# Second attention of a two-block network: position scores from half-width rotary operands, two matmuls at a time in two halves of the PE array

## Chip, cores and metric

One Trainium2 chip, one of its cores. The metric is the device time of one execution in microseconds; a kernel's figure is the median of its runs.

## What is computed

Two layers of a small transformer over x of shape 2 x 1024 x 256, each an attention and a feed-forward part. The change lies in the second layer's attention. There, for each of 16 tiles (128 queries of one of two batches), 16 heads and 77 keys:

```
qc     = q @ w_q_down                                  # 96 latent features per query
q_rope = rope(qc @ w_q_rope)                           # 64 features per head, rotated by the query's position
k_rope = rope(kv_c @ w_k_rope)                         # 64 features, shared by all heads
rope(x) = [x1*cos - x2*sin, x1*sin + x2*cos]           # x1, x2: the two halves of 32 features
scores = (q_nope . k_nope + q_rope . k_rope) * scale
attn   = softmax(where(good, scores, -inf));  out = attn @ v @ w_out
```

The kernel folds w_q_up with the keys (`an`) and w_out with the values (`vw`), so that one tile needs: the latent features `qc`, the content scores from `qc` and `an`, the position scores from rotated queries and rotated keys, a softmax over 8 + 8 heads, and the product with `vw`.

## The kernel before

The stages follow one another: first attention (tiles of 128 queries, about 20 to 145 us), set-up of the second attention's folded weights and the routing (to about 190 us), the expert layers (to about 325 us), the second attention (about 327 to 549 us), the last expert layer. All engines run programs written out by hand, in program order, and are tied together by counted semaphores; there is no planner. In the second attention `pipeline(body)` runs body n for n = -1 to 16; body n works on three tiles at once: n (weights transposed and applied), n+1 (scores and softmax) and n+2 (normalised, transposed, made into latents). A tile's scores are four groups g of four heads, in PSUM banks 0 to 3; groups 0 and 1 are half c = 0 of the softmax, groups 2 and 3 half c = 1.

PE, in the order of body n: `project(g)` (L1788) makes the unrotated rotary features of four heads in one of two PSUM areas, `ROPE[g % 2]`; `nope(g)` (L1794) adds the content scores in three products with split operands; `rope(g)` (L1801) adds the position scores: for each pair q of heads and each of two factors w (cosine, sine) one matmul that contracts all 128 rows of `rot[:, g, w, q]` with the block-diagonal keys `krbd[:, w, v]`. `transpose_weights(c)` (L1769 to L1772) transposes the weights of half c, `apply_weights(c)` (L1779) multiplies them with `vw` in 15 products, `transpose_tile` (L1745) and `latents` (L1751) belong to tile n+2. Each f32 matmul shows as two records. The order is: project 0; transposes of half 0; nope 0, project 1, nope 1, rope 0, project 2, rope 1, nope 2; transposes of half 1; project 3, nope 3, rope 2; transpose_tile; rope 3; apply 0; latents; apply 1.

VectorE (DVE): `rotate(g)` (L1257) multiplies the PSUM features by cosine and by sine in one instruction of 128 x 512 into `rot`; the sum or difference of the two products happens inside PE's accumulation. `mask(c)` (L1265, L1269) moves the scores to SBUF with the mask added and takes their maxima; `total(m, c)` (L1275, L1277) sums the exponentials and inverts the sum; `weights_lo(c)` (L1282 to L1286) makes the low part of the transposed weights; `normalise3` (L1220) prepares tile n+2; `tile_stats` (L1208, L1212) runs in bodies -1 to 2 only; then a statistic (L1321) and the residual addition (L1329), which waits for apply 1.

GpSimd (POOL): per body `norm(n, 1)`, `sub(n+1, 0)`, `norm(n+1, 0)`, `sub(n+1, 1)` (L578 and L582, each a pass over 128 x 616), the low part of the latents (L557), and one slice of the next stage's weights (L600). ScalarE (ACT): the high part of the transposed weights (L827 to L830), `exponentials(c)` (L834), the copies of tile n+2 (L809, L815, L816) and a weight slice (L855).

So one half c of the softmax goes: mask and maxima on DVE, `sub` on POOL, exponential on ACT, `total` on DVE, `norm` on POOL, transposes on PE.

Set-up: SP's queue loads `wr` (L430) with one DMA; PE waits for all these loads at L1571. POOL builds `krbd` (L521 to L531) from products held in the memory of `xn` and `xs`.

Of the kernel before, what the change touches and what calls it, by code (L numbers as in the profile page):

```python
# [5 lines left out]
P = 128  # L6
# [31 lines left out]
NP2 = H // 2  # L38
CW = 19
SCALE = float(np.float32(1.0) / np.float32(np.sqrt(np.float32(2 * RD))))  # L40
# [32 lines left out]
def build(nc, io):  # L73
# [7 lines left out]
    with ExitStack() as st:  # L81
# [79 lines left out]
        def sb(name, shape, dt=F32):  # L161
# [121 lines left out]
        qc_lo = sb("qc_lo", [DQ, 2, P], F32R)  # L283
        rot = sb("rot", [P, 4, 2, 2, P])
        pc = sb("pc", [P, 2, HC, LK])
# [53 lines left out]
            "const_hi const_lo vw_lo mask_ready lo_done qlo kvc_ps kvc_sb kn_ps kn_sb v_ps v_sb a_ps a_sb kr_ps kr_sb kr_mul vw_ps "  # L339
            "vw_sb zero rstd xn_ready xT_ps xT_sb qc_ps qc_sb rope_ps rot_ready s_ps mask_done max_done sub_done exp_done "  # L340
            "sum_done rsum_done norm_done pta_ps ptb_ps pta_ev ptb_ev out_ps x_ready stats").split()}
# [59 lines left out]
        def _(sp):  # L401
# [27 lines left out]
            half = RD // 2  # L429
            sp.dma_start(wr[:].rearrange("c q r -> c (q r)"), io["L1_xattn_w_q_rope"]).then_inc(c_w, 16)  # L430
            for a in range(2):
# [34 lines left out]
        def _(pool):  # L466
# [60 lines left out]
            for w, op in enumerate((ALU.add, ALU.subtract)):  # L527
                for a in range(2):
                    r = slice(RD * a, RD * a + RD)
                    nc.gpsimd.tensor_tensor(krbd[r, w, :, a, :], krp[w][r, 0], krp[w][r, 1], op).then_inc(sC["kr_mul"], 1)  # L530
                    pool.wait_ge(sC["kr_mul"], 6 + 2 * w + a)  # L531

# [40 lines left out]
            def body(i, u):  # L573
                n = 2 * i + u

                def norm(m, c):
                    wait(pool, sC["rsum_done"], 2 * m + c + 1)
                    nc.gpsimd.tensor_tensor(pc[:, c], pc[:, c], bcast(psm[:, c], 2, LK), ALU.mult).then_inc(sC["norm_done"], 1)  # L578

                def sub(m, c):  # L580
                    wait(pool, sC["max_done"], 2 * m + c + 1)
                    nc.gpsimd.tensor_tensor(pc[:, c], pc[:, c], bcast(pmax[:, c], 2, LK), ALU.subtract).then_inc(sC["sub_done"], 1)  # L582

                if live(i, u):
                    norm(n, 1)
                if live(i, u + 1):
                    sub(n + 1, 0)
                    norm(n + 1, 0)
                    sub(n + 1, 1)
                if live(i, u + 2):  # L590
                    latents_lo(i, u + 2)
                if n in STATS:
                    js = STATS[n]
                    deviations_of(n + 4, (every, slice(0, B), slice(js[0], js[-1] + 1)), 2 * n + 6)
                if isinstance(i, int) and n == NT - 1:
                    deviations(sD["aggr"], NT - 2, sD["rstd"], 0, (slice(0, 1), slice(1, TPB - 1)))
# [28 lines left out]
        def _(act):  # L625
# [195 lines left out]
            def body(i, u):  # L821
# [14 lines left out]
                if live(i, u):  # L836
                    weights(0)
                    weights(1)
                if live(i, u + 1):
                    exponentials(0)  # L840
                if live(i, u + 2):
                    evac_xT(i, u + 2)
                    evac_qc(i, u + 2)
# [52 lines left out]
        def _(dve):  # L896
# [353 lines left out]
            def body(i, u):  # L1250
                n = 2 * i + u

                def rotate(g):
                    b, j = tile_at(i, u + 1)
                    wait(dve, sC["rope_ps"], 4 * (n + 1) + g + 1)
                    wait(dve, sC["s_ps"], 2 * n + 1 + g // 2)
                    nc.vector.tensor_tensor(rot[:, g], bcast(ROPE[g % 2].rearrange("p (h q) -> p h q", h=2), 1, 2),  # L1257
                                            bcast(trig[:, :, bass.ds(P * j, P)], 2, 2), ALU.mult).then_inc(sC["rot_ready"], 1)

# [33 lines left out]
                if live(i, u):  # L1293
                    total(n, 1)
                if live(i, u + 2):
                    j2 = (n + 2) // 2
                    dve.wait_ge(sC["rstd"], 4 if j2 == 0 else 6 + 2 * max(g for g in STATS if STATS[g][0] <= j2) + 2)
                    normalise3(i, u + 2)
                if live(i, u + 1):
                    rotate(1)  # L1300
                if live(i, u):
                    weights_lo(0)
                if live(i, u + 1):
                    rotate(2)
                    mask(0)
                    rotate(3)
                if n in STATS:
# [3 lines left out]
                if live(i, u + 1):  # L1311
                    total(n + 1, 0)
                    if live(i, u - 1):
                        wait(dve, sC["x_ready"], n)
                    mask(1)
                if live(i, u - 1):
                    if not live(i, u + 1):
# [112 lines left out]
        def _(pe):  # L1430
# [309 lines left out]
            def transpose_tile(i, s):  # L1740
                m = 2 * i + s
                wait(pe, sC["xn_ready"], m + 1)
                wait(pe, sC["rot_ready"], 4 * m - 1)
                for k in range(DK):
# [15 lines left out]
            def body(i, u):  # L1760
# [22 lines left out]
                def project(g):  # L1783
                    wait(pe, sC["rot_ready"], 4 * (n + 1) + g - 1)
                    if g == 1:
# [11 lines left out]
                def rope(g):  # L1797
                    wait(pe, sC["rot_ready"], 4 * (n + 1) + g + 1)
                    for q in range(2):
                        for w in range(2):  # L1800
                            last = nc.tensor.matmul(ps[:, g, 2 * LK * q:2 * LK * (q + 1)], rot[:, g, w, q, :],  # L1801
                                                    krbd[:, w, v].rearrange("p a k -> p (a k)"),
                                                    start=False, stop=q == 1 and w == 1, skip_group_check=True)
                    if g % 2:
# [5 lines left out]
                if live(i, u):  # L1810
                    transpose_weights(0)
                if live(i, u + 1):
                    wait(pe, sC["qlo"], n + 2)
                    nope(0)
                    project(1)
                    nope(1)
                    rope(0)
                    project(2)
                    rope(1)
                    nope(2)  # L1820
                if live(i, u):
                    transpose_weights(1)
                if live(i, u + 1):
                    project(3)
                    nope(3)
                    rope(2)
                if live(i, u + 2):
                    transpose_tile(i, u + 2)
                if live(i, u + 1):
                    rope(3)  # L1830
                if live(i, u):
                    wait(pe, sC["x_ready"], n)
                    apply_weights(0)
                if live(i, u + 2):
                    latents(i, u + 2)
                if live(i, u):
                    last = apply_weights(1)
# [123 lines left out]
```

## Time and profile before

| | |
|---|---|
| runs | 665.61 us median of 3 (664.33 to 667.67) |
| profiled execution | 664.18 us; its span 662.4 us |
| mean granted TensorE clock | 0.947 |
| busy, share of the span | PE 94%, PE weight load 86%, DVE 74%, ACT 40%, POOL 35% |
| chain that ended last | PE 85%, DVE 6%, POOL 2%, ACT 0% |

The profiled execution took 1.8 us more than its span. "Busy" counts the time in which at least one instruction of the engine ran. On PE a weight load (PEld) and a matmul (PE) of different instructions overlap. A timeline line gives the start, the time from the first start to the last end, the engine, the source line and, in brackets, how long the engine had been idle and who ended that; instructions of one engine overlap a little, so what an instruction costs its engine is the distance to the next start, not its own length.

### The profile page before, as it was taken

What the parts mean: (1) busy time and instruction counts of PE and PEld (TensorE: products, weight loads), DVE (VectorE), ACT (ScalarE), POOL (GpSimd) and SP (SyncE); (2) the same over time, 40 slices, a digit from 0 to 9 for tenths busy, and PEclk for the clock granted to TensorE, in tenths of its full rate; (3) what the DMA queues carried; (4) which work ended last, traced back from release to release, by engine and by line L of the source; (5) the groups of instructions that cost most, each with busy time, mean ns of one, the idle gap of its engine ahead of it and who ended that gap; (6) DMA issues with size and microseconds to landing.
All of it is one profiled execution on the core that took longest, in us unless ns stands there. A gap on an engine that the chain in (4) does not pass through costs nothing.

```text
span 662.4 us, 12929 instructions
## 1 busy us (share of the span) xinstructions
PE 625.4 (94%) x4480; PEld 569.7 (86%) x4480; DVE 489.1 (74%) x1254; ACT 266.3 (40%) x789; POOL 231.0 (35%) x286
## 2 busy tenths in 40 slices
PE   7589999999979999999889999999999988999996
PEld 7478889867869999999689999999999976888885
DVE  4867777764744789985568978777877865888885
ACT  1246556556335766654113232323233222332322
POOL 0522121223532345430135554454345451221211
PEclk9689999998698999999789999999999987999999
DMA  8990000030021111111300000000000000000000
GB/s 234 348 248 4 1 1 2 1 125 20 0 88 49 49 49 49 41 44 19 125 1 1 1 1 1 1 1 2 1 1 1 1 1 0 18 25 25 17 26 24
DMA packets 24245, 27.30 MB, mean 41 GB/s; under 512 B 4851, under 2 KB 22325, under 8 KB 23925
## 3 DMA queue, kind: packets, MB, share of 16 engines
q1 hardware_dynamic: 20197, 19.26, 9.7%
q0 software_dynamic: 1872, 5.11, 2.9%
q10 hardware_dynamic: 2112, 2.10, 1.0%
q8 instruction: 37, 0.61, 0.4%
q14 instruction: 27, 0.22, 0.1%
HBM read 22.27 MB, written 4.19 MB: 40 GB/s over the span
## 4 chain that ended last, share of the span: by engine, by line
PE 85%; DVE 6%; issue 3%; DMA 3%; POOL 2%; ACT 0%; SPq 0%; POOLq 0%; ACTq 0%; DVEq 0%
PE ps L1871 12%; PE ps L1691 11%; PE ps L1801 10%; PE ps L1779 9%; PE ps L1513 5%; PE ps L1698 5%; PE ps L1788 4%; PE ps L1794 4%; PE ps L1554 2%; PE ps L1471 2%; PE ps L1646 2%; PE ps L1503 2%; PE ps L1769 2%; DMA x<-in_x 1%; PE ps L1679 1%
## 5 line engine op out<-in xcount | busy, mean ns | idle before, releaser
L1801 PE MATMUL ps<-krbd,rot 128*128 128x154 f32 x512 | 78.6, 297 | 0.0
L1691 PE MATMUL ps<-work,b 128*128 128x128 f32 x624 | 73.9, 279 | 0.2 <-issue 0.2
L1691 PEld LDWEIGHTS ps<-work,b 128*128 128x128 f32 x624 | 72.7, 196 | 0.5 <-ACT work L771 0.4
L1801 PEld LDWEIGHTS ps<-krbd,rot 128*128 128x128 f32 x512 | 71.9, 193 | 0.0
L548 POOL DMA_INDIRECT lg_all<-xn_dram,tok_i x39 | 39.5, 1014 | 68.3 <-PE ps L1679 52.7
L582 POOL TENSOR_TENSOR pc<-pc,pmax 128x616 f32<-128x616 f32 x32 | 38.9, 1217 | 59.8 <-DVE pmax L1269 59.8
L771 ACT ACTIVATE work<-ps,bst 128x128 f32<-128x128 f32 x156 | 48.9, 364 | 26.3 <-PE ps L1691 26.3
L578 POOL TENSOR_TENSOR pc<-pc,psm 128x616 f32<-128x616 f32 x32 | 39.8, 1245 | 43.5 <-DVE psm L1277 43.5
L1257 DVE TENSOR_TENSOR rot<-ps,trig 128x512 f32<-128x512 f32 x64 | 43.9, 685 | 6.9 <-PE ps L1788 6.6
L1779 PE MATMUL ps<-vw_hi,pcT_hi 128*128 128x256 f32 (+1 forms) x160 | 48.7, 305 | 0.0
L1779 PE MATMUL ps<-vw_hi,pcT_lo 128*128 128x256 f32 (+1 forms) x160 | 46.3, 290 | 0.0
L1779 PE MATMUL ps<-vw_lo,pcT_hi 128*128 128x256 f32 (+1 forms) x160 | 45.7, 285 | 0.0
L1871 PE MATMUL ps<-we_hi,xhi 128*128 128x512 f32 x128 | 43.3, 420 | 0.0
L834 ACT ACTIVATE pc<-pc 128x616 f32<-128x616 f32 x32 | 23.0, 717 | 50.1 <-POOL pc L582 50.1
L827 ACT ACTIVATE pcT_hi<-ps 128x384 fp32r<-128x384 f32 x32 | 15.7, 489 | 66.0 <-PE ps L1769 65.9
L1788 PE MATMUL ps<-qc,wr 96*128 96x128 f32 x256 | 40.6, 282 | 1.1 <-ACT qc_hi L816 1.1
L1871 PE MATMUL ps<-we_lo,xhi 128*128 128x512 f32 x128 | 40.1, 395 | 0.0
L1871 PE MATMUL ps<-we_hi,xlo 128*128 128x512 f32 x128 | 40.1, 395 | 0.0
L1698 PE MATMUL ps<-w,work 128*128 x156 | 39.8, 380 | 0.0
L1358 DVE SCALAR_TENSOR_TENSOR acc<-ps,gates,acc 128x256 f32<-128x256 f32 x80 | 38.3, 479 | 1.3
L610 POOL TENSOR_TENSOR xlo<-xnT,xhi 128x256 fp32r<-128x256 f32 x16 | 11.8, 735 | 74.0 <-ACT xhi L868 74.0
L1513 PEld LDWEIGHTS ps<-vbd,prT 128*128 128x128 f32 (+1 forms) x320 | 37.0, 192 | 0.5 <-DVE xs L1013 0.5
(267 smaller groups left out, 1607.2 us busy)
## 6 DMA issues: line engine op xcount, KB each, us to landing
w<-in_L_ffn_w SPq DMA_DIRECT2D x6, 1024.0 KB
x<-in_x ACTq DMA_DIRECT2D x4, 512.0 KB, 9.7
xn_dram<-xng SPq DMA_DIRECT2D x16, 128.0 KB, 1.8
we<-in_L_ffn_We SPq DMA_DIRECT2D x2, 1024.0 KB, 6.6
out<-y SPq DMA_DIRECT2D x16, 128.0 KB, 1.7
trig<-in_c_trig SPq DMA_DIRECT2D x1, 1024.0 KB, 10.0
b<-in_L_xattn_w_out SPq DMA_DIRECT2D x1, 1024.0 KB, 11.0
b<-in_L_ffn_b SPq DMA_DIRECT2D x1, 1024.0 KB, 4.7
```

The source lines that it names most:

```text
L548: pool.indirect_dma_start(out=g0[:, s, :], out_offset=None, in_=io["xn_dram"], in_offset=bass.IndirectOffsetOnAxis(ap=tok_i[:, c:c + 1], a ...
L578: nc.gpsimd.tensor_tensor(pc[:, c], pc[:, c], bcast(psm[:, c], 2, LK), ALU.mult).then_inc(sC["norm_done"], 1)
L582: nc.gpsimd.tensor_tensor(pc[:, c], pc[:, c], bcast(pmax[:, c], 2, LK), ALU.subtract).then_inc(sC["sub_done"], 1)
L771: last = nc.scalar.activation((h1, h2)[l][:, s, m], ps[:, 3 * l + s, P * m:P * m + P], ACT.Relu, bias=bst[:, s, l, m:m + 1])
L1257: nc.vector.tensor_tensor(rot[:, g], bcast(ROPE[g % 2].rearrange("p (h q) -> p h q", h=2), 1, 2), bcast(trig[:, :, bass.ds(P * j, P)], 2, ...
L1513: last = nc.tensor.matmul(O_[:, c, h0:h0 + nh, :].rearrange("p h v -> p (h v)"), prT[0:rows(j), c, j, :], vbd[0:rows(j), u, c, j, h0:h0 + ...
L1691: last = nc.tensor.matmul(ps[:, 3 * l + s, P * m:P * m + P], stage[:, s, l, k, P * m:P * m + P], (hx, h1)[l][:, s, k, :], start=k == 0, st ...
L1698: last = nc.tensor.matmul(ps[:, s, D:2 * D], h2[:, s, m, :], w0[:, bass.ds(e, 1), HIDDEN, m, :].squeeze(1), start=m == 0, stop=m == DK - 1)
L1779: last = nc.tensor.matmul(ps[:, 7, 0:D], a[r, c, j, :], w[r, u, c, j, :], start=c == 0 and j == 0 and t == 0, stop=c == 1 and j == NJ - 1 ...
L1788: last = nc.tensor.matmul(ROPE[g % 2][:, P * q:P * q + P], wr[:, 2 * g + q, :], qc[:, v, :], start=True, stop=True)
L1801: last = nc.tensor.matmul(ps[:, g, 2 * LK * q:2 * LK * (q + 1)], rot[:, g, w, q, :], krbd[:, w, v].rearrange("p a k -> p (a k)"), start=Fa ...
L1871: last = nc.tensor.matmul(ps[:, g, :], a[:, u, k, :], by_k(w)[:, k, 2 * D * g:2 * D * g + 2 * D], start=t == 0, stop=t == len(terms) - 1)
```

## The change

The query's rotary products are added on DVE and POOL rather than inside PE. The columns of `w_q_rope` are loaded in another order, so that one projection group holds, in 128 rows, 32 features of each of four heads: one area of 128 columns the one half of the features, the other the other half. `rotate` now writes into `turned` (two buffers instead of a slot of `rot` for each group), and a new step `join(g)` adds or subtracts: two instructions of 128 x 128 each, on POOL for g = 0 and 2, on DVE for g = 1 and 3. `rope(g)` still issues four matmuls, but each contracts 64 rows: two heads at rows 0 to 63 into one bank, two heads at rows 64 to 127 into the next bank, alternating. The programs of all engines are reordered: all four projections lie ahead of the first `rope`, the `nope` groups lie in pairs, the latents lie ahead of both `apply` groups; on DVE `total(n+1, 0)` goes behind `mask(1)`, `rotate(3)` ahead of `mask(0)`, `normalise3` behind `weights_lo(0)`; on POOL the latents' low part goes ahead of `norm(n+1, 0)`. The load of `wr` becomes 16 DMAs of 32-column pieces, and `krbd` is built in eight pieces of 32 rows instead of four of 64.

```diff
-CW = 19
+CW = 34
-        rot = sb("rot", [P, 4, 2, 2, P])
+        turned = sb("turned", [P, 2, 2, 2, P])
+        rot = sb("rot", [P, 4, 2, P])
@@ sync
-            sp.dma_start(wr[:].rearrange("c q r -> c (q r)"), io["L1_xattn_w_q_rope"]).then_inc(c_w, 16)
+            for k in range(16):
+                g, t, a, h = k // 8 * 2, k // 4 % 2, k // 2 % 2, k % 2
+                r0 = half * (2 * t + a)
+                h0 = RD * (4 * (g + t) + a) + half * h
+                sp.dma_start(wr[:, 2 * g + (h + a) % 2:2 * g + 4:2, r0:r0 + half],
...
@@ gpsimd
-                for a in range(2):
-                    r = slice(RD * a, RD * a + RD)
-                    nc.gpsimd.tensor_tensor(krbd[r, w, :, a, :], krp[w][r, 0], krp[w][r, 1], op).then_inc(sC["kr_mul"], 1)
-                    pool.wait_ge(sC["kr_mul"], 6 + 2 * w + a)
+                for a in range(4):
+                    r = slice(RD // 2 * a, RD // 2 * (a + 1))
+                    nc.gpsimd.tensor_tensor(krbd[r, w, :, a % 2, :], krp[w][r, 0], krp[w][r, 1], op).then_inc(sC["kr_mul"], 1)
+            pool.wait_ge(sC["kr_mul"], 13)
...
+                def join(g):
+                    wait(pool, sC["turned"], 4 * (n + 1) + g + 1)
+                    wait(pool, sC["s_ps"], 2 * n + 1 + g // 2)
+                    for b, op in enumerate((ALU.subtract, ALU.add)):
+                        last = nc.gpsimd.tensor_tensor(rot[:, g, b], turned[:, 0, 0, b], turned[:, 0, 1, 1 - b], op)
+                    last.then_inc(sC["rot_pool"], 1)
+
+                if live(i, u + 1):
+                    join(0)
                 if live(i, u):
                     norm(n, 1)
                 if live(i, u + 1):
+                    join(2)
                     sub(n + 1, 0)
+                if live(i, u + 2):
+                    latents_lo(i, u + 2)
+                if live(i, u + 1):
                     norm(n + 1, 0)
                     sub(n + 1, 1)
-                if live(i, u + 2):
-                    latents_lo(i, u + 2)
@@ vector
                     wait(dve, sC["rope_ps"], 4 * (n + 1) + g + 1)
+                    wait(dve, sC["rot_dve" if g % 2 else "rot_pool"], 2 * (n + 1) + g // 2)
+                    nc.vector.tensor_tensor(turned[:, g % 2], bcast(ROPE[g % 2].rearrange("p (h q) -> p h q", h=2), 1, 2),
+                                            bcast(trig[:, :, bass.ds(P * j, P)], 2, 2), ALU.mult).then_inc(sC["turned"], 1)
+
+                def join(g):
+                    wait(dve, sC["turned"], 4 * (n + 1) + g + 1)
                     wait(dve, sC["s_ps"], 2 * n + 1 + g // 2)
-                    nc.vector.tensor_tensor(rot[:, g], bcast(ROPE[g % 2].rearrange("p (h q) -> p h q", h=2), 1, 2),
-                                            bcast(trig[:, :, bass.ds(P * j, P)], 2, 2), ALU.mult).then_inc(sC["rot_ready"], 1)
+                    for b, op in enumerate((ALU.subtract, ALU.add)):
+                        last = nc.vector.tensor_tensor(rot[:, g, b], turned[:, 1, 0, b], turned[:, 1, 1, 1 - b], op)
+                    last.then_inc(sC["rot_dve"], 1)
@@ vector, order of body n
                     total(n, 1)
+                if live(i, u + 1):
+                    rotate(1)
+                    join(1)
+                if live(i, u):
+                    weights_lo(0)
...
                     normalise3(i, u + 2)
                 if live(i, u + 1):
-                    rotate(1)
-                if live(i, u):
-                    weights_lo(0)
-                if live(i, u + 1):
                     rotate(2)
+                    rotate(3)
+                    join(3)
                     mask(0)
-                    rotate(3)
...
                 if live(i, u + 1):
-                    total(n + 1, 0)
...
                     mask(1)
+                    total(n + 1, 0)
@@ tensor
                 def rope(g):
-                    wait(pe, sC["rot_ready"], 4 * (n + 1) + g + 1)
-                    for q in range(2):
-                        for w in range(2):
-                            last = nc.tensor.matmul(ps[:, g, 2 * LK * q:2 * LK * (q + 1)], rot[:, g, w, q, :],
-                                                    krbd[:, w, v].rearrange("p a k -> p (a k)"),
-                                                    start=False, stop=q == 1 and w == 1, skip_group_check=True)
+                    wait(pe, sC["rot_dve" if g % 2 else "rot_pool"], 2 * (n + 1) + g // 2 + 1)
+                    c = g // 2 * 2
+                    at_k = 2 * LK * (g % 2)
+                    for b in range(2):
+                        for t in range(2):
+                            r = slice(RD * t, RD * t + RD)
+                            last = nc.tensor.matmul(ps[:, c + t, at_k:at_k + 2 * LK], rot[r, g, b, :], krbd[r, b, v].rearrange("p a k -> p (a k)"),
+                                                    start=False, stop=b == 1, skip_group_check=True)
@@ tensor, order of body n after the change
project 0; transposes of half 0; project 1; nope 0, nope 1; project 2, project 3; rope 0, rope 1;
transposes of half 1; nope 2, nope 3; transpose_tile; rope 2, rope 3; latents; apply 0, apply 1
```

## Rows read from the trace of the kernel before

**Rows 1.** Windows: a first step and a steady step (length, then busy time)
```profile
339.00:352.30 13.30, 11.35 (x74) 10.90 (x75) 9.84 (x24) 3.68 (x11) 6.54 (x7) 0.87 0.00 0
404.63:417.63 13.00, 13.00 (x108) 13.00 (x108) 10.29 (x22) 4.11 (x12) 6.09 (x6) 1.00 0.01 1
```

**Rows 2.** Timeline of PE in the steady step: a rope group and its successor
```profile
410.75 1.21 PE L1801 MATMUL ps<-krbd,rot 128*128 128x154 f32 x8
411.80 0.61 PE L1788 MATMUL ps<-qc,wr 96*128 96x128 f32 x4
```

**Rows 3.** Timeline of PE and PEld in the first attention: four row groups
```profile
95.69 0.81 PE L1523 MATMUL ps<-kbd,qT 32*128 32x154 f32 x16
...
95.69 0.57 PEld L1523 LDWEIGHTS ps<-kbd,qT 32*128 32x128 f32 x16
```

**Rows 4.** Timeline of DVE in the steady step
```profile
409.72 0.78 DVE L1275 TENSOR_REDUCE psm<-pc 128x8 f32<-128x616 f32 x1
410.54 0.20 DVE L1277 RECIPROCAL psm<-psm 128x8 f32<-128x8 f32 x1
410.66 0.38 DVE L1220 TENSOR_SCALAR xn<-x,mv,rstd 128x256 f32<-128x256 f32 x1
410.95 0.68 DVE L1257 TENSOR_TENSOR rot<-ps,trig 128x512 f32<-128x512 f32 x1
411.55 0.55 DVE L1282 TENSOR_TENSOR pcT_lo<-ps,pcT_hi 128x384 fp32r<-128x384 f32 x1
412.02 0.28 DVE L1284 TENSOR_TENSOR pcT_lo<-ps,pcT_hi 128x128 fp32r<-128x128 f32 x1
412.21 0.28 DVE L1286 TENSOR_TENSOR pcT_lo<-ps,pcT_hi 104x128 fp32r<-104x128 f32 x1
412.45 0.69 DVE L1257 TENSOR_TENSOR rot<-ps,trig 128x512 f32<-128x512 f32 x1
413.50 0.80 DVE L1265 TENSOR_TENSOR pc<-ps,negm 128x616 f32<-128x616 f32 x1 [0.36 <-PE ps L1801]
414.33 0.80 DVE L1269 TENSOR_REDUCE pmax<-pc 128x8 f32<-128x616 f32 x1
415.04 0.68 DVE L1257 TENSOR_TENSOR rot<-ps,trig 128x512 f32<-128x512 f32 x1
```

**Rows 5.** Timeline of POOL in the steady step
```profile
406.85 1.22 POOL L582 TENSOR_TENSOR pc<-pc,pmax 128x616 f32<-128x616 f32 x1 [0.32 <-DVE pmax L1269]
408.02 0.46 POOL L557 TENSOR_TENSOR qc_lo<-qc,qc_hi 96x128 fp32r<-96x128 f32 x1
...
415.20 1.22 POOL L582 TENSOR_TENSOR pc<-pc,pmax 128x616 f32<-128x616 f32 x1 [3.09 <-DVE pmax L1269]
```

**Rows 6.** Timeline of ACT in the steady step: an exponential
```profile
416.45 0.72 ACT L834 ACTIVATE pc<-pc 128x616 f32<-128x616 f32 x1 [1.38 <-POOL pc L582]
```

**Rows 7.** Timelines of DVE and POOL around 246 us
```profile
245.06 0.41 DVE L1145 TENSOR_TENSOR vsum<-vsum,work 128x256 f32 x1
...
245.87 2.23 DVE L1145 TENSOR_TENSOR vsum<-vsum,work 128x256 f32 x1
...
246.32 1.49 POOL L552 TENSOR_TENSOR an_lo<-anope,an_hi 96x616 fp32r<-96x616 f32 x1
```

**Rows 8.** Timelines of POOL and DVE around 25 us
```profile
24.65 2.94 POOL L488 TENSOR_TENSOR vbd<-prT,vmask 128x128 f32<-128x128 f32 x8
...
24.75 2.99 DVE L910 TENSOR_SCALAR xn<-x,mv,rstd 128x256 f32<-128x256 f32 x1 [2.57 <-POOL vbd L488]
```

**Rows 9.** Timeline of DVE: the tile statistics of body -1
```profile
336.46 1.40 DVE L1208 BATCH_NORM_STATS2 st_all<-x 128x6 f32<-128x256 f32 x4
```

**Rows 10.** Timelines of SP's queue and PE: load of wr, first matmul behind the wait
```profile
42.63 1.93 SPq L430 DMA_DIRECT2D wr<-in_L_xattn_w_q_rope  x1
...
145.72 0.74 PE L1576 MATMUL ps<-ctxT,b 128*64 128x154 f32 x4
```

**Rows 11.** Groups by line: POOL's work behind the making of krbd
```profile
L537 POOL TENSOR_TENSOR payload<-lg_all,thl 128x640 fp32r<-128x640 f32 x4 | 8.0, 2041 | 6.5 <-issue 6.5
```

More of the change, by code:

```diff
@@ L339, in build @@
             "const_hi const_lo vw_lo mask_ready lo_done qlo kvc_ps kvc_sb kn_ps kn_sb v_ps v_sb a_ps a_sb kr_ps kr_sb kr_mul vw_ps "
-            "vw_sb zero rstd xn_ready xT_ps xT_sb qc_ps qc_sb rope_ps rot_ready s_ps mask_done max_done sub_done exp_done "
+            "vw_sb zero rstd xn_ready xT_ps xT_sb qc_ps qc_sb rope_ps turned rot_dve rot_pool s_ps mask_done max_done sub_done exp_done "
             "sum_done rsum_done norm_done pta_ps ptb_ps pta_ev ptb_ev out_ps x_ready stats").split()}
@@ L429, in _ @@
             half = RD // 2
-            sp.dma_start(wr[:].rearrange("c q r -> c (q r)"), io["L1_xattn_w_q_rope"]).then_inc(c_w, 16)
+            for k in range(16):
[3 more added lines that the diff above has]
+                sp.dma_start(wr[:, 2 * g + (h + a) % 2:2 * g + 4:2, r0:r0 + half],
+                             io["L1_xattn_w_q_rope"].rearrange("c (s r) -> c s r", r=2 * RD)[:, h0 // (2 * RD):h0 // (2 * RD) + 2, h0 % (2 * RD):h0 % (2 * RD) + half]).then_inc(c_w, 16)
             for a in range(2):
@@ L838, in body @@
                     weights(1)
+                if live(i, u + 2):
+                    evac_xT(i, u + 2)
                 if live(i, u + 1):
@@ L841, in body @@
                 if live(i, u + 2):
-                    evac_xT(i, u + 2)
                     evac_qc(i, u + 2)
@@ L1742, in transpose_tile @@
                 wait(pe, sC["xn_ready"], m + 1)
-                wait(pe, sC["rot_ready"], 4 * m - 1)
+                wait(pe, sC["turned"], 4 * m - 1)
                 for k in range(DK):
@@ L1783, in project @@
                 def project(g):
-                    wait(pe, sC["rot_ready"], 4 * (n + 1) + g - 1)
+                    wait(pe, sC["turned"], 4 * (n + 1) + g - 1)
                     if g == 1:
@@ L1812, in body @@
                 if live(i, u + 1):
+                    project(1)
                     wait(pe, sC["qlo"], n + 2)
                     nope(0)
-                    project(1)
                     nope(1)
+                    project(2)
+                    project(3)
                     rope(0)
-                    project(2)
                     rope(1)
-                    nope(2)
                 if live(i, u):
@@ L1823, in body @@
                 if live(i, u + 1):
-                    project(3)
+                    nope(2)
                     nope(3)
-                    rope(2)
                 if live(i, u + 2):
@@ L1829, in body @@
                 if live(i, u + 1):
+                    rope(2)
                     rope(3)
+                if live(i, u + 2):
+                    latents(i, u + 2)
                 if live(i, u):
@@ L1833, in body @@
                     apply_weights(0)
-                if live(i, u + 2):
-                    latents(i, u + 2)
-                if live(i, u):
                     last = apply_weights(1)
```

## The prediction

> **What bounds the kernel now.** I read the page first (busy shares, then the chain), then the windows of single steps, then each engine's timeline over one step, and last the places where DVE and POOL work together. The chain of waits lies on PE for 85% of the span, and in the second attention it never leaves PE once the first tiles are through. A step (one tile) takes 13.00 us there, and PE is busy in all 13.00 of them, at the full granted clock, while DVE is busy for 10.29, POOL for 6.09 and ACT for 4.11 [rows 1]. So PE sets the pace, and a cut of PE's work is worth its time until the next loop of waits takes over. The question is how near that loop is, above all as the change puts work on DVE and POOL.
>
> **PE's part.** Now a rope group holds PE for 1.05 us (its first start to the successor's, 410.75 to 411.80), 0.131 per record; its 1.21 us reach 0.29 past the start of its last record, which is thus how long one takes to pass [rows 2]; four groups are 4.2 us of a step. Afterwards a group has the same eight records, but in two halves of the array. That halves of the array work side by side is shown by the first attention, which does it with four groups of 32 rows: 16 records of 154 columns within 0.81 us, less 0.29 for the last to pass, so 0.52 for all starts, four rounds of 0.13 [rows 3]. Two halves give eight records in four rounds: 0.53 us, and 2.1 us less in a step. Against that, PE enters and leaves the halved array four times a step. At such an entry the first weight load and the first matmul start together at 95.69 [rows 3], so a load that is otherwise hidden (0.11 to 0.19) lies open, and the drain of the last matmul, up to 0.29, may lie open too. I take 0.2 a switch, bounds 0 and 0.3: 0.8 a step. PE then needs 13.0 - 2.1 + 0.8 = 11.7 us. The regrouping of nope, latents and apply only changes the order; I cost it at nothing, bounds -0.3 and 0.3, hidden because PE will no longer be what ends last.
>
> The Trainium skill (TensorEngine Tiling (Array Packing), Key Properties) says that changing the tiling mode drains TensorE; by that rule the switches sit at the upper end and PE needs 12.1.
>
> **The loop that takes over.** I walk once around half 1 of the softmax in the new program order, with the distances between starts of [rows 4]. On DVE, from the start of `total(n, 1)`: sum 0.82 and reciprocal 0.12; rotate 1 0.60; join 1; low weights 0.90 (411.55 to 412.45); normalise 0.29; rotates 2 and 3 1.20; join 3; mask 0.83 and maxima 0.71; low weights 0.90; mask 0.83 and maxima 0.71; then, which is new at this place, `total(n+1, 0)`: 0.82, and 0.20 until the reciprocal is there. The joins have no row. Each waits for the rotate just ahead of it to land (0.69 + 0.03 instead of 0.60: 0.12), then issues two instructions of 128 x 128, 0.19 apart as at 412.02 and 412.21; I take 0.52 a join, bounds 0.40 and 0.70. Sum on DVE: 8.93 + 1.04 = 9.97. Then `norm(n+1, 0)` on POOL (0.08 to wake, as from the end of the maxima, 415.12, to `sub` at 415.20; 1.18 to the next start, 406.85 to 408.02), behind it in POOL's program `sub(n+1, 1)` 1.22 [rows 5], 0.03 to ACT, the exponential 0.72 [rows 6], 0.03 back to DVE's `total(n+1, 1)`: 3.26. The circle takes **13.2 us**, and no wait of it is for PE. Before, the same circle left out the joins, and `total(n+1, 0)` stood ahead of `mask(1)`, so that norm 0 ran on POOL beside mask 1 and was not in it: 13.2 - 1.04 - 1.18 = 11.0, under PE's 13.0. So even without any disturbance the gain on PE ends at 13.2, above the present step.
>
> **The disturbance.** A DVE instruction that reads two SBUF operands took 0.41 us, and 2.23 when a POOL instruction of 1.49 came into it, ending 0.29 after that had ended [rows 7]; three more of its 39 did the same. A one-operand scalar instruction, otherwise 0.41, took 2.99 beside eight POOL instructions in a row, and got through only at the end of the row [rows 8]. Today's steady step has no DVE instruction with two SBUF operands; the joins are such. And they meet POOL: counted from the start of `total(n, 1)`, POOL's weight slice ends at 1.05 (it waits for ACT's slice, which follows the exponential), join 0 takes two instructions 0.37 apart (eight in 2.94, [rows 8]), norm(n, 1), ready at 1.10, follows without a gap at 1.79 and ends at 3.01. DVE's join 1 is ready at 1.66, inside that row. I take it that it waits for its end: done at about 3.3 instead of 2.15, 1.15 more; join 3 meets the end of join 2 and loses 0.1. Bounds 0 and 1.5. The step is then 13.2 + 1.25 = **14.5 us**, 1.5 over the present.
>
> The Trainium skill (SBUF — State Buffer, the shared port pair) says that DVE with two SBUF inputs and GpSimd lock each other out of one pair of ports for a whole instruction, whichever comes first. The trace agrees on the length; in [rows 7] DVE had started 0.45 earlier and lost all the same, so the measurement is harsher than "first come".
>
> **Sum.** Eleven steady steps: 11 x 1.5 = 16.5. Bodies 0 to 2 also carry the tile statistics on DVE (1.7 us for four tiles, its 1.40 [rows 9] and the 0.3 behind it; half of that in body 2), which hid in DVE's idle time and now lie in its circle: with the 1.5 of these three steps, less what the slow first steps (13.30 us at a granted clock of 0.87, [rows 1]) already paid, 6. The last full step and the drain, where two joins and the longer softmax follow one another: 1.5 + 2. The making of `krbd` (eight pieces, 0.37 each, 3.0 instead of 2.1 us) lies in front of 6.5 us in which POOL waits [rows 11]; nothing, and 0.9 without that cover. The 15 more DMAs on SP's queue are 15 x 0.6, 9 us from 42.6 on (the load of `wr` itself occupied 1.93), some ten for the landing; PE asks for them at 145.7 [rows 10], and the stores behind them in the queue start at about 135: nothing. Together +26: 664.2 + 26 = **690 us** for the profiled execution; the median of the runs shown lies 1.4 above that execution, which I leave inside the range.
>
> **Rivals.**
> 1. *The joins slip in between POOL's instructions.* Each then waits 0.2 to 0.3 for the instruction in progress: step 13.6 to 13.7, 12 x 0.65 = 8, plus 5 at the ends: 677. For it: in [rows 7] the waiting was for one instruction; against: eight in a row in [rows 8].
> 2. *No disturbance.* Step 13.2: 12 x 0.2 = 2.4, plus 4 for the statistics and 1 for the drain: 671 to 672. Where joins cost their lower bound too, 13.0 and about 668.
> 3. *It gets faster.* The circle would have to close in under 12.7 us: from there on the step falls by what is left down to PE's 11.7. That takes 0.5 us less than the rows add up to; with a step of 12.5 it is 664 - 12 x 0.5, and nothing at the ends, 658. Against it: the DVE stretch is one program in order, with distances that repeat in every step.
> 4. *The halves don't work side by side.* PE keeps its 4.2 us and pays the switches: 13.0 + 0.8 = 13.8 plus the wait of project 3 for rotate 1 (about 1): 14.8, just over the circle: 694. Against it: [rows 3].
> 5. *The clock falls.* PE would be idle for nearly 3 of 14.5 us, in pieces of up to 1.5; in the first step, with 1.95 idle of 13.30, the granted clock was 0.87 [rows 1]. At that clock all the steady way PE's 11.7 become 13.4 and their waits reach into the circle, some 1 us a step: 702.
>
> **Chances.** The forecast 0.57; rival 1 0.15; rival 2 0.09, and with the joins at their lower bound 0.05 (within 0.5%, which is about what can be told from no change here); rival 3 0.04; rival 4 0.03; rival 5 0.07. A range of 669 to 699 leaves out rival 3, most of 5 and the low end of 2, at most 2 in 10. Faster 0.04, same 0.06, slower 0.90.
>
> **What would show it.** A steady step of 14.5 us with PE busy for well under 13; rope groups of 0.5 us; at each step DVE's join behind rotate 1 with a length over 1 us that ends with POOL's norm, and the join behind rotate 3 nearly undisturbed; DVE with hardly an idle gap between `total(n, 1)` and the last reciprocal; ACT's exponential of half 1 ending what DVE waits for. If the steps are 13.2 the port is wrong; if PE is still busy all the time, the circle is.

## The result, and the profile after

The changed kernel took **689.64 us** (median of 4 runs, 687.41 to 694.63), the kernel before on the same chip 666.64 (4 runs, 664.33 to 668.95): ratio 1.0348, 95% interval 1.0304 to 1.0392. Forecast were 690.0, from 669 to 699. Run once more, the changed kernel took 687.95 against 664.67, ratio 1.0352 (1.0321 to 1.0382).

The profiled execution took 694.63 us with a span of 692.8. Of its 30 us over the one of before, 6.5 lie ahead of the second attention, which begins at 334.03 instead of 327.49. They are not the change's: in the repeat's profile it begins at 326.98. The second attention itself, from its first projection to its last apply, took 245.1 us (334.03 to 579.16) instead of 220.8 (327.49 to 548.25): 24.4 more, against 26 forecast. The medians differ by 23.0.

The page of the profile first: busy shares, the chain, and those groups whose idle time tells most.

```profile
PE 624.5 (90%) x4480; PEld 549.4 (79%) x4480; DVE 521.9 (75%) x1318; ACT 265.1 (38%) x789; POOL 259.1 (37%) x354
...
PE 55%; DVE 22%; POOL 10%; issue 9%; DMA 3%; ACT 1%; SPq 0%; POOLq 0%; DVEq 0%; ACTq 0%
...
L1831 PE MATMUL ps<-krbd,rot 64*128 64x154 f32 x512 | 48.2, 322 | 3.7 <-DVE rot L1282 3.2
...
L1300 DVE TENSOR_REDUCE psm<-pc 128x8 f32<-128x616 f32 x32 | 25.3, 790 | 26.0 <-ACT pc L851 26.0
```

The chain's share on PE fell from 85% to 55%; DVE, POOL and their hand-overs took it. DVE's `total` now waits 26.0 us in all, and what it waits for is ACT's exponential. The windows of three steps out of four in a row (columns as in [rows 1]):

```profile
422.67:437.16 14.49, 12.44 (x109) 11.14 (x108) 12.44 (x26) 3.98 (x12) 7.72 (x11) 1.00 0.00 1
...
451.66:467.44 15.78, 13.92 (x109) 12.55 (x108) 12.65 (x26) 4.03 (x12) 8.87 (x12) 0.89 0.00 0
467.44:480.74 13.30, 12.22 (x108) 11.12 (x107) 12.28 (x25) 3.98 (x12) 6.52 (x10) 1.00 0.01 2
```

A step is 14.5 us, as forecast, PE busy for 12.4 of it. A long and a short one (15.78 and 13.30, together 29.08) recur every four steps; more on them at the end. Now one step on DVE, answering to [rows 4]:

```profile
425.78 0.79 DVE L1300 TENSOR_REDUCE psm<-pc 128x8 f32<-128x616 f32 x1 [1.78 <-ACT pc L851]
...
426.73 0.65 DVE L1275 TENSOR_TENSOR turned<-ps,trig 128x512 f32<-128x512 f32 x1
427.42 1.64 DVE L1282 TENSOR_TENSOR rot<-turned 128x128 f32<-128x128 f32 x2
...
430.16 1.28 DVE L1275 TENSOR_TENSOR turned<-ps,trig 128x512 f32<-128x512 f32 x2
431.47 0.67 DVE L1282 TENSOR_TENSOR rot<-turned 128x128 f32<-128x128 f32 x2
...
436.81 0.20 DVE L1302 RECIPROCAL psm<-psm 128x8 f32<-128x8 f32 x1
...
440.27 0.80 DVE L1300 TENSOR_REDUCE psm<-pc 128x8 f32<-128x616 f32 x1 [1.77 <-ACT pc L851]
```

And POOL in the same step, then ACT's exponential of half 1:

```profile
426.82 0.86 POOL L594 TENSOR_TENSOR rot<-turned 128x128 f32<-128x128 f32 x2
427.64 1.26 POOL L584 TENSOR_TENSOR pc<-pc,psm 128x616 f32<-128x616 f32 x1
...
437.09 1.22 POOL L584 TENSOR_TENSOR pc<-pc,psm 128x616 f32<-128x616 f32 x1 [0.50 <-DVE psm L1302]
438.27 1.22 POOL L588 TENSOR_TENSOR pc<-pc,pmax 128x616 f32<-128x616 f32 x1
```

```profile
439.52 0.72 ACT L851 ACTIVATE pc<-pc 128x616 f32<-128x616 f32 x1 [3.46 <-POOL pc L588]
```

The circle can be walked in these lines: `total(n, 1)` at 425.78, everything on DVE up to the reciprocal at 436.81, POOL's norm 0 at 437.09 and `sub` of half 1 right behind it at 438.27, the exponential at 439.52, the next `total(n, 1)` at 440.27: 14.49 us. No step of it is PE's. Join 1 begins at 427.42, 0.22 before norm(n, 1), and is through 0.16 after that has ended (427.64 + 1.26 = 428.90; 427.42 + 1.64 = 429.06). Join 3 takes 0.67. The 1.64 are two instructions, and apart they show what each waits for:

```profile
427.42 0.41 DVE L1282 TENSOR_TENSOR rot<-turned 128x128 f32<-128x128 f32 x1
...
427.75 1.30 DVE L1282 TENSOR_TENSOR rot<-turned 128x128 f32<-128x128 f32 x1
```

The first begins while the second instruction of POOL's join 0 is under way (427.23 to 427.68) and ends 0.15 after it; the second begins 0.11 after the norm and ends 0.15 after that. Undisturbed, in the run with both edits below, each takes 0.28.

On PE, [rows 2] have these successors:

```profile
428.08 0.79 PE L1831 MATMUL ps<-krbd,rot 64*128 64x154 f32 x8
429.11 0.80 PE L1831 MATMUL ps<-krbd,rot 64*128 64x154 f32 x8 [0.24 <-DVE rot L1282]
...
431.84 1.32 PE L1831 MATMUL ps<-krbd,rot 64*128 64x154 f32 x16
433.09 0.68 PE L1778 MATMUL ps<-xnT,wqd 128*96 128x128 f32 x4
```

Two groups hold PE for 1.25 us (431.84 to 433.09), where one took 1.05. The load of `wr` occupies SP's queue for 10.63 us (from 43.46 on) instead of 1.93. PE's first matmul behind its wait comes at 151.71 in this execution and at 145.48 in the repeat's, 145.72 before [rows 10]; these DMAs cost nothing.

### The profile page after: what moved, and what is told of

Its sections match the earlier page's. It is cut to its first block, busy times and chain, and to the rows that moved or that the text cites. A ratio compares the mean times of both kernels' runs of the same rounds, so it can differ in the third digit from the quotient of the medians.

```text
span 692.8 us, 13138 instructions
## 1 busy us (share of the span) xinstructions
PE 624.5 (90%) x4480; PEld 549.4 (79%) x4480; DVE 521.9 (75%) x1318; ACT 265.1 (38%) x789; POOL 259.1 (37%) x354
## 4 chain that ended last, share of the span: by engine, by line
PE 55%; DVE 22%; POOL 10%; issue 9%; DMA 3%; ACT 1%; SPq 0%; POOLq 0%; DVEq 0%; ACTq 0%
PE ps L1899 12%; PE ps L1718 10%; PE ps L1540 5%; PE ps L1725 5%; DVE rot L1282 3%; DVE pc L1290 3%; POOL pc L584 3%; POOL pc L588 3%; PE ps L1581 2%; DVE turned L1275 2%; DVE psm L1300 2%; PE ps L1498 2%; PE ps L1673 2%; PE ps L1530 2%; DMA x<-in_x 1%
## 5 line engine op out<-in xcount | busy, mean ns | idle before, releaser
L1815 PE MATMUL ps<-qc,wr 96*128 96x128 f32 x256 | 42.9, 294 | 15.5 <-DVE turned L1275 13.9
L1831 PE MATMUL ps<-krbd,rot 64*128 64x154 f32 x512 | 48.2, 322 | 3.7 <-DVE rot L1282 3.2
L1815 PEld LDWEIGHTS ps<-qc,wr 96*128 96x128 f32 x256 | 36.4, 203 | 19.0 <-DVE turned L1275 16.8
L1831 PEld LDWEIGHTS ps<-krbd,rot 64*128 64x128 f32 x512 | 37.2, 194 | 11.9 <-DVE rot L1282 6.2
L1300 DVE TENSOR_REDUCE psm<-pc 128x8 f32<-128x616 f32 x32 | 25.3, 790 | 26.0 <-ACT pc L851 26.0
L1275 DVE TENSOR_TENSOR turned<-ps,trig 128x512 f32<-128x512 f32 x64 | 42.0, 674 | 3.3 <-PE ps L1815 2.9
L594 POOL TENSOR_TENSOR rot<-turned 128x128 f32<-128x128 f32 x64 | 27.9, 455 | 32.4 <-DVE turned L1275 32.4
L1540 PEld LDWEIGHTS ps<-vbd,prT 128*128 128x128 f32 (+1 forms) x320 | 39.1, 200 | 0.5 <-DVE xs L1031 0.5
```

The source lines that it names most:

```text
L1275: nc.vector.tensor_tensor(turned[:, g % 2], bcast(ROPE[g % 2].rearrange("p (h q) -> p h q", h=2), 1, 2), bcast(trig[:, :, bass.ds(P * j, P ...
L1540: last = nc.tensor.matmul(O_[:, c, h0:h0 + nh, :].rearrange("p h v -> p (h v)"), prT[0:rows(j), c, j, :], vbd[0:rows(j), u, c, j, h0:h0 + ...
L1815: last = nc.tensor.matmul(ROPE[g % 2][:, P * q:P * q + P], wr[:, 2 * g + q, :], qc[:, v, :], start=True, stop=True)
L1831: last = nc.tensor.matmul(ps[:, c + t, at_k:at_k + 2 * LK], rot[r, g, b, :], krbd[r, b, v].rearrange("p a k -> p (a k)"), start=False, sto ...
```

## The experiments

Times are medians; the ratio is to the kernel before in the same session: 664.67 us (15 runs) for the first four kernels, 665.63 (7 runs) for the next four, 664.87 (7 runs) for the last three. Steps are the steady ones of each profile, from one first projection to the next.

**The changed kernel again** (no edit).

> The changed kernel itself, once more. Circle theory (the step is set by the circle of waits around half 1 of the softmax, with join 1 held up by POOL): 23 us over the kernel before, steady step 14.5 us, join 1 about 1.6 us long. The profiled execution had 6.5 us of its excess in front of the second attention: if that belongs to the 16 loads of wr it is there again, if it belongs to that execution it is gone. PE theory (the halved array with its switches sets the step): the same total, but PE without idle time.

687.95 us, step 14.5 with the same pattern. The front of the kernel is as it was before the change.

**POOL: `sub(n+1, 1)` ahead of `norm(n+1, 0)`.** This takes norm 0 out of the circle.

```diff
+                    sub(n + 1, 1)
                     norm(n + 1, 0)
-                    sub(n + 1, 1)
```

> The changed kernel with POOL's sub(n+1, 1) ahead of norm(n+1, 0). Circle theory: a pass of norm of 1.18 us leaves the circle, and more goes because norm(n, 1) and join 0 then meet join 1 elsewhere; step 12.8 to 13.3, total 664 to 671, 18 to 26 us under the changed kernel. PE theory: step stays at 14.5, no change. Port alone (only the hold-up of join 1 matters): no change either, since join 1 still meets POOL.

664.11 us, ratio 0.9978 (0.9948 to 1.0008); step 12.93. The whole loss is gone with two lines swapped. Norm 0 had taken 1.18 of the circle, and join 1 takes 1.01 instead of 1.64, as POOL's row reaches it at another phase (norm(n, 1) ran from 425.99 to 427.21). That is 1.81 us; 1.57 of it shows, because another circle now ends last: sub 1, norm 0, PE's transposes and project 1, for which DVE waits 0.67 us ahead of rotate 1.

```profile
425.82 0.69 DVE L1275 TENSOR_TENSOR turned<-ps,trig 128x512 f32<-128x512 f32 x1 [0.67 <-PE ps L1815]
426.55 1.01 DVE L1282 TENSOR_TENSOR rot<-turned 128x128 f32<-128x128 f32 x2
```

**DVE: `join(1)` behind `weights_lo(0)`.** The join then starts when most of POOL's norm(n, 1) is over.

```diff
                     rotate(1)
-                    join(1)
                 if live(i, u):
                     weights_lo(0)
+                if live(i, u + 1):
+                    join(1)
```

> The changed kernel with DVE's join(1) behind weights_lo(0) rather than ahead of it. Circle theory with the port: POOL's row of join 0 and norm has nearly passed when join 1 comes, which then takes 0.4 to 0.5 us instead of 1.6; step 13.6, total 675 to 678. Without a port (join 1 is just long): the same instructions in another order, step 14.5, 690. PE theory: rope 1 comes later, so the step grows.

682.12 us, ratio 1.025 (1.0211 to 1.0289); step 13.8. The direction is the expected one, the size **missed** (13.6 and 675 to 678): join 1 takes 1.05 here, still 0.57 above what it takes alone, since norm(n, 1) ran from 423.88 to 425.09 and the join from 424.39.

**Both.**

> Both edits together. Circle theory: both reliefs add up until PE takes over at its 11.7 to 12.1 us of work: step 12.0 to 12.4, total 652 to 658, faster than the kernel before. PE theory: 690. If switches of the array cost more than 0.3 each, the step ends higher, 12.5 to 13, with PE busy all the time.

658.31 us, ratio 0.9917 (0.9881 to 0.9953): 0.8% under the kernel before, clear of the noise but small. Step 12.27 with PE busy for 11.81 of it, join 1 0.48 us:

```profile
425.81 0.48 DVE L1282 TENSOR_TENSOR rot<-turned 128x128 f32<-128x128 f32 x2
```

**The joins on DVE with one operand** (order of the changed kernel). It leaves out half of the rotary sum of groups 1 and 3, and reads one SBUF operand instead of two.

```diff
-                    for b, op in enumerate((ALU.subtract, ALU.add)):
-                        last = nc.vector.tensor_tensor(rot[:, g, b], turned[:, 1, 0, b], turned[:, 1, 1, 1 - b], op)
+                    for b in range(2):
+                        last = nc.vector.tensor_reduce(rot[:, g, b], turned[:, 1, 0, b].unsqueeze(2), AX.X, ALU.add)
```

> The changed kernel with DVE's two joins as reductions over one element: they read one SBUF operand in place of two and write the same 128 x 128 (so half of the rotary sum of groups 1 and 3 is left out). Port theory: join 1 is not held up by POOL, the step falls from 14.5 to 13.2 or 13.3 (the bare circle), total 668 to 671. Rival (join 1 is long because SBUF to SBUF work of this size is long, or because writes collide): the joins keep their 1.6 us, 688. Second rival (any DVE read of what DVE has just written waits): the same.

669.56 us, ratio 1.0064 (1.0039 to 1.0089). The step is 13.13. Both joins take 0.48 us, beside the same row of POOL, which is untouched:

```profile
431.66 0.48 DVE L1282 TENSOR_REDUCE rot<-turned 128x128 f32<-128x128 f32 x2
...
434.56 0.48 DVE L1282 TENSOR_REDUCE rot<-turned 128x128 f32<-128x128 f32 x2
```

```profile
431.06 0.87 POOL L594 TENSOR_TENSOR rot<-turned 128x128 f32<-128x128 f32 x2
431.89 1.22 POOL L584 TENSOR_TENSOR pc<-pc,psm 128x616 f32<-128x616 f32 x1
```

Take the excess of both joins (1.64 - 0.48 and 0.67 - 0.48, together 1.35) from 14.49: 13.14. So no other disturbance is needed, and the undisturbed circle is the 13.2 of the forecast. The run also changes the kind of instruction; but the join of two operands takes the same 0.48 where POOL has passed (the run with both edits).

**`total(n+1, 0)` ahead of `mask(1)` again**, the one move of DVE's program that I had blamed for 1.18 us of the circle.

```diff
+                    total(n + 1, 0)
                     mask(1)
-                    total(n + 1, 0)
```

> The changed kernel with total(n+1, 0) ahead of mask(1) again, POOL's order left. The prediction put the 1.18 us of norm 0 in the circle down to this placement: by it the step falls to 13.3, total 670. Rival: total 0 cannot start before the exponential of half 0, which comes 1.2 us after the low weights end, so DVE idles there instead and mask 1 is later by the same; step 14.5 to 14.6, total 688: then the part that matters is POOL's order alone.

687.76 us, ratio 1.0323 (1.028 to 1.0366), step 14.62: nothing came back. DVE now waits 1.22 us for the exponential of half 0 ahead of mask 1, and `sub` of half 1 follows the maxima at once (0.32 idle on POOL, norm 0 is done by then):

```profile
432.15 0.80 DVE L1300 TENSOR_REDUCE psm<-pc 128x8 f32<-128x616 f32 x1 [1.22 <-ACT pc L851]
```

```profile
433.27 1.22 POOL L584 TENSOR_TENSOR pc<-pc,psm 128x616 f32<-128x616 f32 x1 [0.29 <-DVE psm L1302]
434.80 1.22 POOL L588 TENSOR_TENSOR pc<-pc,pmax 128x616 f32<-128x616 f32 x1 [0.32 <-DVE pmax L1294]
```

One wait was exchanged for another of about the same size; of the two stories in the expectation, the rival came true.

**The kernel before with half-width rope matmuls.** `rot` as before, each matmul contracts 64 rows, two halves in turn; it leaves out one product of each group's pair.

```diff
-                    for q in range(2):
-                        for w in range(2):
-                            last = nc.tensor.matmul(ps[:, g, 2 * LK * q:2 * LK * (q + 1)], rot[:, g, w, q, :],
...
+                    for w in range(2):
+                        for t in range(2):
+                            r = slice(RD * t, RD * t + RD)
+                            last = nc.tensor.matmul(ps[:, c + t, at_k:at_k + 2 * LK], rot[r, g, w, 0, :],
```

> The kernel before with only PE's rope in halves: four matmuls of 64 rows, alternating between the halves, reading rows of the old rot (one product of each group is left out and the sum is not formed, so the position scores are others). No join, old orders. PE theory of the prediction: rope groups of 0.53 us, four entries and four exits of the halved array in a step (each group stands alone here, so eight switches at 0.2): 13.0 - 2.1 + 1.6 = 12.5 us a step, bounds 10.9 and 13.3; total 656. If a switch costs nothing, the circle of 11.0 ends it: 638. If halves don't overlap: 13.0 or more, 664 to 690.

658.31 us, ratio 0.9904 (0.9878 to 0.9931); step 12.46 with PE busy throughout. This is PE's part of the change by itself. With four groups that are entered and left one by one, the step should fall by 2.1 and pay x for each of eight switches: 13.00 - 2.1 + 8x = 12.46, so x is 0.195, where I had taken 0.2. This x is an estimate and hangs on the 2.1, which came from [rows 3]; the traces bear that out, as eight further records cost 1.25 - 0.72 = 0.53 us. One group, from its first start to its successor's, is 0.72 us instead of 1.05, and a further 0.1 lies ahead of it (423.00 to 423.23, where 0.14 is usual) and behind it (the successor takes 0.71 instead of 0.61):

```profile
423.00 0.30 PE L1794 MATMUL ps<-an_hi,qc_lo 96*128 96x308 f32 x1
423.23 0.80 PE L1804 MATMUL ps<-krbd,rot 64*128 64x154 f32 x8
423.95 0.71 PE L1788 MATMUL ps<-qc,wr 96*128 96x128 f32 x4
```

The Trainium skill (TensorEngine Tiling (Array Packing), Key Properties) has a change of the tiling mode drain TensorE; the trace agrees that a switch has a price, by that estimate 0.195 us, but it is below the 0.29 that the last matmul needs to pass.

**The kernel before with `total(n+1, 0)` behind `mask(1)`.**

```diff
-                    total(n + 1, 0)
...
                     mask(1)
+                    total(n + 1, 0)
```

> The kernel before with total(n+1, 0) behind mask(1), nothing else. Circle theory: norm 0 enters the circle of 11.0 us, which becomes 12.2, still under PE's 13.0: no change, 0 to 2 us at the ends (statistics). Rival (the order by itself costs on the way, whatever PE does): 14 us or more.

680.67 us, ratio 1.023 (1.0204 to 1.0256), step 13.87: **missed**. The expectation had looked at the softmax circle alone; another one closed, through PE. POOL:

```profile
429.34 1.22 POOL L578 TENSOR_TENSOR pc<-pc,psm 128x616 f32<-128x616 f32 x1 [3.95 <-DVE psm L1277]
430.52 1.22 POOL L582 TENSOR_TENSOR pc<-pc,pmax 128x616 f32<-128x616 f32 x1
431.69 0.45 POOL L557 TENSOR_TENSOR qc_lo<-qc,qc_hi 96x128 fp32r<-96x128 f32 x1
```

and PE behind it, then DVE:

```profile
432.20 0.41 PE L1794 MATMUL ps<-an_hi,qc_hi 96*128 96x308 f32 x1 [0.59 <-POOL qc_lo L557]
```

```profile
440.56 0.80 DVE L1265 TENSOR_TENSOR pc<-ps,negm 128x616 f32<-128x616 f32 x1 [1.13 <-issue]
```

The late norm 0 pushes `sub` and the latents' low part; PE's first nope waits for that; all its groups follow without a gap up to rope 3 (at 439.26), behind which mask 1 can start, and behind that, now, `total(n+1, 0)` and norm 0 (443.2).

**The same, with the latents' low part ahead of norm 0** on POOL, as the change has it.

```diff
                     sub(n + 1, 0)
+                if live(i, u + 2):
+                    latents_lo(i, u + 2)
+                if live(i, u + 1):
                     norm(n + 1, 0)
                     sub(n + 1, 1)
```

> The kernel before with total(n+1, 0) behind mask(1), as in e8 (step 13.87, 680.7 us), and now the low part of the latents ahead of norm(n+1, 0) in POOL's program, as the change has it. Theory (e8 lost its 0.87 us a step because norm(n+1, 0) and sub(n+1, 1), late by the moved total, stood in POOL's program ahead of the latents' low part, for which PE's first nope waits): PE gets it in time, the step is 13.0 to 13.1 and the time 664 to 667. Rival (the moved total costs through DVE's own order or the softmax circle): the step stays at 13.5 to 13.9, the time at 675 to 681.

675.18 us, ratio 1.0132 (1.0081 to 1.0183), step still 13.82: the theory missed again, the rival was nearer. Pieces of its chain of waits, in order of time:

```profile
426.56 0.46 POOL qc_lo L557
427.02 1.18 POOL pc L578
428.19 1.19 POOL pc L582
...
429.40 0.73 ACT pc L835
...
432.13 1.31 PE ps L1802 x8
...
439.38 0.45 PE ps L1752 x4
...
440.37 0.46 POOL qc_lo L557
```

Now norm 0 waits for the latents' low part, and the circle is latents (PE), their low part, norm 0, sub 1 (POOL), exponential, `total(n, 1)`, rotate 1, rope 1 and PE up to the next latents. In both walks norm 0 ahead of sub 1 is a link; that it is the one that hurts is argued from them, as no run swapped the two in the kernel before.

**Three more moves on top of both.** POOL: the latents' low part behind norm 0. DVE: `normalise3` between rotates 2 and 3, so that join 3 comes after POOL's join 2; the tile statistics behind `total(n+1, 0)`.

```diff
                     rotate(2)
+                if live(i, u + 2):
...
+                    normalise3(i, u + 2)
+                if live(i, u + 1):
                     rotate(3)
```

> The kernel of e4 (both reorderings) with three more moves: on POOL the low part of the latents goes behind norm(n+1, 0), on DVE normalise3 goes between rotate 2 and rotate 3, so that join 3 starts after join 2 has passed, and the tile statistics of the first bodies go behind total(n+1, 0). Theory (the step of e4, 12.27 us, is still a circle over DVE, POOL and ACT, not PE's own work): the step goes to about 12.0 and the time to about 655. Rival (at 12.27 PE's own work and its waits are already the bound): the step stays at 12.2 to 12.3 and the time at 658.

**650.92 us**, ratio 0.9769 (0.9717 to 0.982), the fastest here; step 11.96, and PE is the bound again:

```profile
422.61:434.57 11.96, 11.92 (x108) 11.07 (x107) 10.92 (x25) 4.10 (x13) 7.69 (x11) 1.00 0.01 1
```

Both joins on DVE are free of POOL now (0.48 and 0.49). What each of the three moves gave by itself was not run.

**The two halves not in turn** (on top of both): rows 0 to 63 first, then rows 64 to 127.

```diff
-                    for b in range(2):
-                        for t in range(2):
+                    for t in range(2):
+                        for b in range(2):
```

> The kernel of e4 with one edit: rope issues the two matmuls of rows 0 to 63 first and then the two of rows 64 to 127, instead of alternating. The same eight records of the same shape. Theory (the halves work side by side only when neighbours in the program lie in different halves; 2.1 us of a step come from that): a rope group goes from about 0.72 to about 1.0 us, at the least; two neighbours of the four (the second and third matmul) still lie in different halves, so part of the gain stays. With four groups that is 1.1 to 2.1 us more PE work in a step; PE becomes the bound: step 13.0 to 13.8, time 668 to 680. Rival (the gain in PE's time does not come from the alternation, or PE is not the bound by a wide margin): step 12.3, time 658.

657.72 us, ratio 0.9868 (0.9817 to 0.992), step 12.3, as with the halves in turn (658.31): the expectation of a longer group **missed**. Two groups take 1.35 us instead of 1.25, and these 0.2 us a step go into the 0.4 that PE was idle:

```profile
425.74 1.42 PE L1832 MATMUL ps<-krbd,rot 64*128 64x154 f32 x16
427.09 0.55 PE L1797 MATMUL ps<-ident,pc 128*128 128x128 f32 x3
```

## Why the prediction held, and where it did not

- **The circle.** Right in its links and its length. Forecast 13.2 without disturbance; 13.13 with one-operand joins. Taking norm 0 out of it, by POOL's order, gave back 1.57 us a step, join 1's gain included.
- **The disturbance.** Right in place and size, coarser in how it comes about: +1.15 for join 1 forecast, 1.64 - 0.48 = 1.16 measured, ending 0.16 behind POOL's norm; join 3 0.1 forecast, 0.19 measured. Undisturbed, a join is 0.48, taken 0.52. The price depends on how much of POOL's instruction is left when the join arrives: 1.64, 1.05 and 0.48 us where it started 0.22 before norm(n, 1), 0.51 into it, and after it. The times of rivals 1 and 2 fall with it. But the join did not wait for POOL's whole row: each of its two instructions waited for the one POOL instruction then under way, as rival 1 has it, and the first got through between join 0 and the norm. That one of the two was the long norm made the whole row's end come out right.

  The Trainium skill (SBUF — State Buffer, the shared port pair) has the two engines exclude each other by whole instructions when DVE reads two SBUF inputs; with one operand in place of two and POOL unchanged the delay is gone, which agrees. The page gives the ports to whichever starts first. The prediction held [rows 7] against that, and the joins don't: both instructions of join 1 began after the POOL instruction that they waited for. In [rows 7] a POOL instruction was under way too when DVE began, an indirect DMA from 245.33 to 246.29; beside such a one alone, in the same stage, an equal DVE instruction took 0.41 (at 244.13, the POOL one from 244.07 to 245.02). So why DVE lost there stays open.
- **PE's part.** 11.7 us forecast. PE is busy for 11.81 us of a step with both edits, and for 11.92 in the fastest version, 0.1 to 0.2 above that; the 0.2 a switch was 0.195, and what makes up the rest was not looked for. Rival 4, that the halves don't work side by side, put the step at 13.0 or more with half-width matmuls alone; it was 12.46. Nor is a matmul of 64 rows quicker by itself: in the set-up of the kernel before, sixteen records that all lie in rows 0 to 63 take 2.19 us (154.99 to 157.18), 0.137 each, where a record of 128 rows takes 0.131.

```profile
154.99 2.36 PE L1587 MATMUL ps<-b 64*128 64x154 f32 x16
157.18 0.94 PE L1593 MATMUL ps<-b 64*128 64x154 f32 x6
```

- **What failed: "before, `total(n+1, 0)` stood ahead of `mask(1)`, so that norm 0 ran on POOL beside mask 1 and was not in it: 13.2 - 1.04 - 1.18 = 11.0".** The circle of the changed kernel was summed rightly, but the cause of norm 0's place in it was read too narrowly; and no run shows the 11.0 of the kernel before (its halved matmuls alone show that it is at most 12.46). Putting `total` back gives nothing (687.76), because with rotate 3 and join 3 ahead of mask 0 the exponential of half 0 comes 1.22 us late for it; and moving it in the kernel before costs 15 us through a circle over PE that I had not looked for. The number that the sum needed, 13.2, does not rest on this step. The cheap way out, swapping two lines on POOL, does not follow from it either, and I named none.
- **The sum.** From the lengths of single steps of the two traces: body -1 -1.6 (forecast 0), bodies 0 to 2 +5.5 (6), body 3 +3.5 and the ten after it +13.9 (together 17.4; 16.5), last step and drain +3.1 (3.5). Total 24.4 against 26. That 690.0 came so near to 689.64 is partly luck: the forecast put 26 on top of an execution of 664.2, while the medians differ by 23.0 and that of the kernel before was 666.64.
- **Rival 5, the falling clock,** was there in small (below); **SP's queue and `krbd`** cost nothing, as forecast.

So the gain on PE was real, 1.0 us a step in the fastest version, and the change paid for it with a DVE instruction in POOL's way and one POOL instruction in the softmax circle; the fastest version has neither.

## What to carry to other kernels

When work moves from the bounding engine to others, walk the circle of the longest recurrence over all in-order programs, and then each other circle that a moved instruction enters: an instruction that is only *ahead of* a link in its engine's program is in the circle as much as the link. A DVE instruction with two SBUF operands is priced by what POOL does at the moment when it starts; move it by one instruction, or give it one operand, before giving the idea up. And try the order of the second engine first: two lines on POOL were worth 24 us here, the halved matmuls alone 7.

## What was not expected of the hardware

**The clock.** PE's idle pieces add up to 2 us in a 14.5 us step. In one step of four the granted clock then fell to its lower level (0.50 of 2.4 GHz is 1.2 GHz) for about 3.5 us. Windows of the profiled execution of the changed kernel:

```profile
456.00:457.50 1.50, 1.10 (x10) 0.98 (x12) 1.47 (x3) 0.00 (x0) 1.50 (x3) 1.00 0.00 0
457.50:458.50 1.00, 0.77 (x10) 0.54 (x8) 1.00 (x3) 0.00 (x0) 0.36 (x1) 0.88 0.00 0
458.50:459.50 1.00, 1.00 (x9) 0.69 (x6) 1.00 (x4) 0.00 (x0) 0.00 (x0) 0.50 0.00 0
```

Ahead of the fall PE was busy for 1.10 of 1.50 and 0.77 of 1.00 us. The neighbouring steps of 14.5 us had as much idle time and no fall, so that the idle time brings the fall is not shown. This makes the 15.78 step; the next is 13.30, because the circle over DVE hardly noticed: the two last 29.08 instead of 28.99. It is cheap here, where PE had slack; what it costs a kernel bound by PE no run shows.

**Matmuls of different halves seem to overtake one another.** With the halves not in turn, two groups took 1.35 us. Sixteen records one after another would need 16 x 0.131, 2.1 us, and pairs only where neighbours differ would need clearly more than 1.25. The group's first two records start within 0.02 us of each other (one takes 0.39 here), though the program has four records of the same half first:

```profile
425.74 0.41 PE L1832 MATMUL ps<-krbd,rot 64*128 64x154 f32 x2
```

In one half, records start 0.13 apart (the sixteen above). So PE seems to start the second half's matmuls while those of the first half, ahead of them in its program, still wait for their turn. The set-up of the kernel before has a longer row, at the lower clock: six records of one half, then six of the other, 0.257 apart within a half. One after another their starts would take 11 x 0.257 = 2.8 us; they and the 0.46 of the last take 2.37 together:

```profile
162.95 2.37 PE L1615 MATMUL ps<-vw,b 64*96 64x154 f32 x12
```

The trace doesn't name the half of a record, so this stays an inference from the starts.
